# Attention probabilities transposed by the DMA engines in place of TensorE

### What does this kernel compute?

```python
scores = (jnp.einsum('bshd,bthd->bhst', q_nope, k_nope) + jnp.einsum('bshd,btd->bhst', q_pe, k_pe)) * scale
scores = jnp.where(causal[None, None], scores, jnp.finfo(scores.dtype).min)
probs = jax.nn.softmax(scores, axis=-1)
out = jnp.einsum('bhst,bthd->bshd', probs, v).reshape(b, s, NH * V_DIM)
return out @ wo.T
...
x = x + s * g      # s: attention, g: silu(base linear + LoRA experts)
```

### What was edited?

The probabilities stay in rows when they are split. ScalarE writes the f16 high half and VectorE the f16 low half next to it in one buffer `PQ` of twice the step's width. SyncE transposes both halves with one DMA transpose per step into one of eight buffers `PT`. TensorE no longer transposes probabilities; its latent products take `PT` as stationary tiles and run four steps behind instead of two. The split of step n+1 is done in step n. SyncE's program is unrolled instead of looped, some start-up buffers move to make room, and the output transposes and the normalisation of a block come one step later.

```diff
+LAG = 4
+NPT = 8
...
-    if s % 8 == 5 and OPI * it + s // 8 >= 1:
+    if s % 8 == 6 and OPI * it + s // 8 >= 1:
         out.append(("OT", OPI * it + s // 8 - 1))
...
-        Ph = [sb(f"probsTh{i}", [P, S], f16) for i in range(4)]
-        Pl = [sb(f"probsTl{i}", [P, S], f16) for i in range(4)]
+        PQ = [sb(f"probsHL{i}", [P, 2 * S], f16) for i in range(4)]
...
+        PT = [sb(f"probsT{i}", [P, 2 * NQ, P], f16) for i in range(NPT)]
...
+            def transpose_probs(n):
+
+                w = (n % NQ + 1) * P
+                sp.wait_ge(s_pl, n + 1)
+                if n >= NPT:
+                    sp.wait_ge(s_PV, n - NPT + 1)
+                sp.dma_start_transpose(PT[n % NPT][:, 0:2 * w // P, :], PQ[n % 4][:, 0:2 * w]).then_inc(s_pt[n % NPT], 16)
+
+            def step(k, s):
+                if SPI * k + s + 1 < NN:
+                    transpose_probs(SPI * k + s + 1)
                 for kind, p in fillers(k, s):
                     if kind == "q":
-                        swap(it, p)
+                        swap(k, p)
...
-            def transposes(it, n):
-                pe.wait_ge(s_exp, W(it, n + 1, SPI))
-                if n >= 2:
-                    pe.wait_ge(s_pl, W(it, n - 1, SPI))
-                for k in range(n % NQ + 1):
-                    mm = pe.transpose(tBank[n % 2][:, k * P:(k + 1) * P], Pr[n % 4][:, k * P:(k + 1) * P], ident[:, :])
-                mm.then_inc(s_T, 1)
-
             def times_latents(it, n):
...
-                pe.wait_ge(s_pl, W(it, n + 1, SPI))
+                pe.wait_ge(s_pt[n % NPT], W(it, 16 * (n // NPT + 1), 16 * SPI // NPT))
...
-                    for a, c in ((Ph, ch), (Ph, cl), (Pl, ch)):
-                        mm = pe.matmul(dst, a[n % 4][:, k * P:(k + 1) * P], c[:, b * NQ + k, :],
+                    for a, c in ((k, ch), (k, cl), (qt + 1 + k, ch)):
+                        mm = pe.matmul(dst, PT[n % NPT][:, a, :], c[:, b * NQ + k, :],
                                        start=(m == 0), stop=(m == last))
...
-                transposes(it, n)
                 if n + 2 < NN:
                     scores(it, n + 2)
                 for kind, i in fillers(k, s):
                     fill[kind](it, i)
-                if n >= 2:
-                    times_latents(it, n - 2)
+                if n >= LAG:
+                    times_latents(it, n - LAG)
...
-                act.activation(Ph[n % 4][:, 0:w], tBank[n % 2][:, 0:w], ACT.Copy, scale=PS).then_inc(s_ph, 1)
+                act.activation(PQ[n % 4][:, 0:w], Pr[n % 4][:, 0:w], ACT.Copy, scale=PS).then_inc(s_ph, 1)
...
-                high_probs(it, n)
+                if n + 1 < NN:
+                    high_probs(it, n + 1)
...
-                dve.scalar_tensor_tensor(out=Pl[n % 4][:, 0:w], in0=tBank[n % 2][:, 0:w], scalar=PS,
-                                         in1=Ph[n % 4][:, 0:w], op0=ALU.mult, op1=ALU.subtract).then_inc(s_pl, 1)
+                dve.scalar_tensor_tensor(out=PQ[n % 4][:, w:2 * w], in0=Pr[n % 4][:, 0:w], scalar=PS,
+                                         in1=PQ[n % 4][:, 0:w], op0=ALU.mult, op1=ALU.subtract).then_inc(s_pl, 1)
```

More of the change, by code:

```diff
@@ L130, in attention_kernel @@
         SQ = sb("SQ", [P, S])
[L131 to L134, removed]
         kvcol = sb("kvcol", [P, 1])
@@ L154, in attention_kernel @@
         hwT = sb("hwT", [P, NT, P])
+        hw = gate[:, NT - 2:NT, :].rearrange("p a (t c) -> p (a t) c", t=4)
         w1raw = Wbuf[:, 0:KD * C1].rearrange("p (k c) -> p k c", k=KD)
@@ L192, in attention_kernel @@
         s_S, s_max, s_exp = sem("scores"), sem("row_max"), sem("row_exp")
-        s_T, s_ph, s_pl = sem("probsT"), sem("probsT_high"), sem("probsT_low")
+        s_ph, s_pl = sem("probs_high"), sem("probs_low")
+        s_pt = [sem(f"probs_transposed{i}") for i in range(NPT)]
         s_PV, s_ri, s_o = sem("latent_out"), sem("row_sums_inverted"), sem("latent_out_normed")
@@ L233, in attention_kernel @@
         kvw_s = st("kvw_s", [P, KL])
-        hw = st("hw", [P, NT, NE * R])
+        CK, SK = st("CK", [P, NQ, ROPE]), st("SK", [P, NQ, ROPE])
+        qwb, kvwb = st("qwb", [P, QL]), st("kvwb", [P, KL])
         start_ctx.close()
@@ L295, in swap @@
                 sp.dma_start(qs[i][KL + 1:P:2, :], q32[i][KL:P:2, :]).then_inc(s_sw[i], 16)
-            def step(it, k, s):
+            def transpose_probs(n):
[7 more added lines that the diff above has]
+                    transpose_probs(SPI * k + s + 1)
                 for kind, p in fillers(k, s):
                     if kind == "q":
-                        swap(it, p)
+                        swap(k, p)
                 for kind, p in fillers(k, s - 3) if s >= 3 else ():
                     if kind in ("A", "M") and p + 2 < NP:
-                        sp.wait_ge(s_drained, W(it, DR[kind, p], DPI))
+                        sp.wait_ge(s_drained, DR[kind, p])
                         if kind == "A":
[L306 to L312, removed]
+                            sp.wait_ge(s_wr, p + 1)
+                        load(k, p, p + 2, 0 if kind == "A" else 1)
+            transpose_probs(0)
+            for k in range(NI):
                 for s in range(SPI):
[L314 to L317, removed]
+                    step(k, s)
             sp.wait_ge(s_drained, DR["M", NP - 1])
@@ L563, in _ @@
                 step(NI - 1, NI - 1, s)
-            for n in (NN - 2, NN - 1):
-                kind, i = DRAIN[n - NN + 2]
-                fill[kind](0, i)
+            for n in range(NN - LAG, NN):
+                if n >= NN - 2:
+                    kind, i = DRAIN[n - NN + 2]
+                    fill[kind](0, i)
                 times_latents(0, n)
@@ L659, in high_probs @@
                 w = (n % NQ + 1) * P
-                act.wait_ge(s_T, W(it, n + 1, SPI))
+                act.wait_ge(s_exp, W(it, n + 1, SPI))
                 if n >= 4:
-                    act.wait_ge(s_PV, W(it, n - 3, SPI))
-                act.activation(Ph[n % 4][:, 0:w], tBank[n % 2][:, 0:w], ACT.Copy, scale=PS).then_inc(s_ph, 1)
+                    act.wait_ge(s_pt[(n - 4) % NPT], W(it, 16 * ((n - 4) // NPT + 1), 16 * SPI // NPT))
+                act.activation(PQ[n % 4][:, 0:w], Pr[n % 4][:, 0:w], ACT.Copy, scale=PS).then_inc(s_ph, 1)
             def high_wb(i):
@@ L723, in _ @@
             exps(0, 1)
+            high_probs(0, 0)
             for s in range(SPI):
@@ L1031, in row_max @@
                 dve.wait_ge(s_S, W(it, n + 1, SPI))
-                if n >= 4:
-                    dve.wait_ge(s_T, W(it, n - 3, SPI))
                 dve.tensor_tensor_reduce(Pr[n % 4][:, 0:w], sBank[n % 2][:, 0:w], mask[:, S - w:S], -1.0, 3e38,
@@ L1058, in step @@
                     drain(it, item)
-                low_probs(it, n)
-                if s % 8 == 3 and n > 8:
+                if n + 1 < NN:
+                    low_probs(it, n + 1)
+                if s % 8 == 4 and n > 8:
                     normalise_block(it, OPI * k + s // 8 - 1)
@@ L1067, in _ @@
             drain_base(3)
+            low_probs(0, 0)
             for s in range(SPI):
```

### What did one profiled run look like?

One profiled execution on the slowest core, in us unless ns is written; L12 is line 12 of the kernel. 1 busy time (PEld: TensorE's weight loads), 2 busy tenths in 40 slices (PEclk: granted clock), 3 DMA queues, 4 the chain that ended last, 5 costly groups with the idle time before them and its releaser, 6 DMA issues.

```text
span 572.6 us, 14134 instructions
## 1 busy us (share of the span) xinstructions
PE 537.8 (94%) x4624; PEld 430.1 (75%) x4624; DVE 400.6 (70%) x1155; ACT 385.3 (67%) x1050; POOL 370.7 (65%) x317
## 2 busy tenths in 40 slices
PE   4888899999999999999999999999999999999854
PEld 3766777877887878778877887788878887888643
DVE  6987674487666766676667767766676667766877
ACT  3533674478567866787578767876688668866750
POOL 0646475467747775777757865786678667874365
PEclk9999999999999999999999999999999999999998
DMA  8530010032102320131013100320033002200043
GB/s 283 183 115 1 10 52 10 11 93 61 52 19 58 97 50 10 50 110 50 10 50 101 51 18 18 105 79 18 9 93 76 33 18 60 61 19 21 1 147 148
DMA packets 16019, 35.12 MB, mean 61 GB/s; under 512 B 3376, under 2 KB 4016, under 8 KB 15856
## 3 DMA queue, kind: packets, MB, share of 16 engines
q1 hardware_dynamic: 15552, 33.70, 20.1%
q10 hardware_dynamic: 432, 1.00, 0.5%
HBM read 24.60 MB, written 2.10 MB: 47 GB/s over the span
## 4 chain that ended last, share of the span: by engine, by line
PE 82%; DVE 11%; issue 3%; ACT 2%; DMA 1%; POOL 0%; SPq 0%; ACTq 0%; POOLq 0%
PE bank L483 20%; PE bank L430 14%; PE bank L492 13%; PE bank L402 13%; PE bank L505 10%; PE bank L411 3%; PE bank L387 2%; PE bank L419 2%; PE bank L446 2%; PE bank L467 1%; PE bank L351 1%; DVE probs L1034 1%; DVE acc L1084 1%; DMA xin<-in_x 1%; DVE probsTl L1041 1%
## 5 line engine op out<-in xcount | busy, mean ns | idle before, releaser
L1034 DVE CUSTOM_DVE_ANT_0 probs<-bank,mask 128x128 f32<-128x128 f32 (+3 forms) x256 | 124.5, 487 | 122.1 <-PE bank L483 119.8
L654 ACT ACTIVATE probs<-probs,nmax 128x128 f32<-128x128 f32 (+3 forms) x256 | 143.8, 562 | 86.2 <-DVE nmax L1034 84.8
L791 POOL TENSOR_TENSOR ql<-q,qh 128x512 fp32r<-128x512 f32 x64 | 82.6, 1291 | 134.9 <-ACT qh L647 134.0
L663 ACT ACTIVATE probsTh<-bank 128x128 f16<-128x128 f32 (+3 forms) x256 | 109.2, 426 | 36.4 <-PE bank L492 33.6
L1041 DVE SCALAR_TENSOR_TENSOR probsTl<-bank,probsTh 128x128 f16<-128x128 f32 (+3 forms) x256 | 124.2, 485 | 9.5 <-ACT probsTh L663 7.9
L492 PE MATMUL bank<-ident,probs 128*128 128x128 f32 x640 | 120.6, 287 | 6.1 <-DVE probsTl L1041 2.9
L505 PEld LDWEIGHTS bank<-ch,probsTh 128*128 128x128 f16 x640 | 58.1, 98 | 57.5 <-issue 40.3
L483 PE MATMUL bank<-kTh,qh 128*128 128x128 f32 (+3 forms) x256 | 100.9, 394 | 0.0
L505 PE MATMUL bank<-ch,probsTh 128*128 128x64 f16 x640 | 84.9, 196 | 0.0
L765 POOL TENSOR_TENSOR q<-q,CQ 64x512 f32<-64x512 f32 x61 | 78.2, 1282 | 9.6 <-POOL QWl L755 2.7
L505 PE MATMUL bank<-ch,probsTl 128*128 128x64 f16 x640 | 83.0, 193 | 0.0
(11 more groups left out here) (135 smaller groups left out, 1077.9 us busy)
## 6 DMA issues: line engine op xcount, KB each, us to landing
Wbuf<-in_wp SPq DMA_DIRECT2D x16, 576.0 KB, 4.0
qs<-q SPq DMA_DIRECT2D x122, 64.0 KB, 2.0
Wbuf<-in_wp SPq DMA_DIRECT2D x16, 448.0 KB, 3.6
xin<-in_x SPq DMA_DIRECT2D x8, 256.0 KB, 4.8
Wbuf<-in_x SPq DMA_DIRECT2D x1, 2048.0 KB, 9.0
out<-acc SPq DMA_DIRECT2D x8, 256.0 KB, 2.0
Wbuf<-in_wb SPq DMA_DIRECT2D x1, 1024.0 KB, 8.5
Wbuf<-in_w ACTq DMA_DIRECT2D x2, 456.0 KB, 5.3
```

What stands on the lines that cost most here:

```text
L654: act.activation(Pr[n % 4][:, 0:w], Pr[n % 4][:, 0:w], ACT.Exp, bias=nmax[:, n % 8:n % 8 + 1], scale=-1.0, accum_out=sums[:, (u // 2) % 4, ...
L663: act.activation(Ph[n % 4][:, 0:w], tBank[n % 2][:, 0:w], ACT.Copy, scale=PS).then_inc(s_ph, 1)
L791: pool.tensor_tensor(ql[u % 4][:, :], q32[u % 2][:, :], qh[u % 4][:, :].bitcast(f32), ALU.subtract)\
L1034: dve.tensor_tensor_reduce(Pr[n % 4][:, 0:w], sBank[n % 2][:, 0:w], mask[:, S - w:S], -1.0, 3e38, ALU.add, ALU.min, nmax[:, n % 8:n % 8 + ...
```

### What were the times without the change?

| what | before |
|---|---|
| median of three runs | 576.15 us |
| profiled execution, own time | 574.41 us |
| its span | 572.6 us |
| TensorE (PE) busy | 537.8 us, 94% |
| VectorE (DVE) busy | 400.6 us, 70% |
| ScalarE (ACT) busy | 385.3 us, 67% |
| GpSimd (POOL) busy | 370.7 us, 65% |
| bytes moved by DMA | 35.12 MB, mean 61 GB/s |
| granted TensorE clock, mean | 0.997 |

### What happened to the run time?

Change in run time: +6.1%.

The kernel after takes 610.98 us (610.71 to 612.73, 4 runs) against 576.2 us: the ratio is 1.0608 (95% interval 1.0587 to 1.0629). It is 35 us slower, where 64 us less were forecast. The profiled execution has a span of 608.9 us.

What follows compares the result with a forecast made beforehand. The prediction took TensorE to bound the 256 steps: 576 us, less 74 us of transposes taken off it, plus 10 us for new waits and a longer drain, gave 512 us, with a range of 498 to 630 us.

Steps and rivals of the forecast that it cites:

- the changed split of the probabilities: ScalarE's copy and VectorE's subtraction stay about the same size, reading SBUF instead of PSUM; no time was added for them.
- The saving of 74 us: TensorE's f32 probability transposes, 120.6 us busy, count by their 13% share of the 572.6 us chain: 74 us.
- The 10 us for new waits: 10 us added for waits that become visible once TensorE is faster, and for the longer drain at the end.
- let them fit in the steps: A DMA transpose per step, estimated 0.7 to 1.1 us, fits steps of about 1.6 us; lag hides about 6 us.
- The rival of the prediction: Transposes at half the weight loads' rate or worse: 72 GB/s, 2.3 us a step, 665 us; slower had chance 0.35.
- the stated range: For the whole kernel, 498 to 630 us around 512 us, because no row shows a DMA transpose.
- the 42 MB of added traffic: Over the 256 steps, DMA transposes of both f16 halves move 164 KB each, 42 MB in all.
- the room for delayed swaps: GpSimd waits 134.0 us for ScalarE, about 2 us per unit, so a swap delayed behind a transpose has some room.

### Why was the prediction wrong?

The prediction of 512 us took 74 us of transposes off TensorE, put the changed split of the probabilities at nothing, and added 10 us of new waits. The kernel took 611.0 us: 99 us above the forecast, and 35 us above the kernel before.

- **The main cause of the slowdown: the split moved from PSUM to SBUF.** The prediction said that ScalarE's copy and VectorE's subtraction "stay as instructions of about the same size; they only read SBUF instead of PSUM". That step failed: a term put at nothing cost 21.6 to 25 us. After the change the subtraction that makes the low half has both inputs in SBUF. Beside a GpSimd instruction it then took 680 to 1,177 ns, by width; where GpSimd was idle it took 283 to 688 ns, as before. Its mean went from 485 to 827 ns, and VectorE had 87 us more work. Changing only that operand in the kernel before, with TensorE's transposes kept, raised 576.3 to 601.4 us. Writing the exponentials to PSUM in the kernel after, so that the subtraction reads PSUM again, lowered 611.0 to 589.4 us and the subtraction to 486 ns; ScalarE's exponentials and split copies also became 26 and 30 ns shorter there. Whether the time is lost through the late low half or through GpSimd's rotary operations, which the same overlap slowed from 1,282 to 1,528 ns, was not separated.
- **The saving of 74 us did not show in full.** It was the transposes' share of the chain that ended last. TensorE's busy time fell only from 537.8 to 513.2 us, by 24.6 us. It fell by 37.9 us with the DMA transposes left out and the split on PSUM, and by 49.7 us (to 488.1) with query products and high query halves a step earlier as well. In the kernel before, other matmuls run beside the transposes for all but 26.1 of their 120.6 us (worked out from starts and modelled ends), so taking them out frees less than their share of the chain. A lower clock takes back some of it: TensorE ran 69.0 us of the span after at 1.2 GHz, the lower of its two levels, against 5.6 us before. How much that costs was not separated. It does not explain the 21.6 us of the split, for with the exponentials in PSUM 68.3 us still ran at 1.2 GHz.
- **The 10 us for new waits was too small.** TensorE's idle time rose from 34.8 to 95.7 us. With no DMA transposes at all and the split back on PSUM it was still 64.3 us, and the kernel took 568.1 us. There TensorE waits most for the low half of a query, which passes through a query product, a copy, a swap and four GpSimd operations two units ahead. Copying the high query half earlier took that wait from 20.1 to 4.3 us and left the kernel at 570.0 us, as the wait for row maxima rose from 4.7 to 16.5 us in its place; so it is not the bound by itself. Query products and high halves a step earlier gave 555.8 us, with waits for row maxima (14.1 us), rope weights (10.0 us) and normalised outputs (8.3 us) left. That TensorE alone would reach the 502 us of 576 less 74 was never shown.
- **The DMA transposes are neither free nor the main cause.** The prediction let them fit in the steps, at an estimated 0.7 to 1.1 us each. The data moved at about that pace: the packets of SyncE's queue took 20.1% of 16 engines' span before and 60.0% after, by estimate 0.98 us more per transpose. But SyncE spends 1.2 us on issuing one (median), and it lands 2.9 us after issue. Leaving them out of the changed kernel gained only 5.5 us (611.0 to 605.5), with the slow subtraction still there; with the split on PSUM it gained 21.3 us (589.4 to 568.1), with the schedule mended as well 19.8 us (575.6 to 555.8). Whether late landings act at TensorE or at ScalarE's wait for a free buffer stays open.
- **The sum of the miss.** Taken away in this order, the split accounts for 21.6 us and the DMA transposes for 21.3 us of the 99 us. About 56 us are left at 568.1 us: 36 us of TensorE's saving that did not show in its busy time, and 20 us of idle time beyond the 10 us that were added.
- **The rival of the prediction was the wrong one.** It made the kernel slower by transposes at 72 GB/s, 2.3 us each and 665 us in all; 164 KB in 0.98 us are 167 GB/s, an estimate. That the time lies in the stated range, on the slower side, is luck: the range was widened for the transposes' rate, and the slowdown came from the split.
- **What held:** the 42 MB of added traffic (77.06 less 35.12 MB), and the room for delayed swaps. They do get delayed behind transposes, 1.74 us after the query's copy in place of 0.03, but issuing them first, alone, left the time at 612.9 us.

### What carries over to other kernels?

When an operand moves from PSUM to SBUF, cost the instruction anew: look whether it then has two SBUF inputs and what GpSimd does at that time. A share of the chain that ended last is not yet a saving: see how much of it runs beside other work of the same engine. Before subtracting it from the time, follow the other engines' loops and note how much waiting is left in each; here the loop over the queries, 14.92 us per two units, had about 2.5 us of waiting left, against 2.3 us to be saved. Take suspected costs away one by one and also together: the transposes were worth 5.5 us or 21 us, depending on what else was still in the way.

### What did the hardware show that was not expected?

- A VectorE subtraction with both inputs in SBUF took 1.35 us on 128 x 384 beside a GpSimd operation, and 0.56 us with one input in PSUM beside the same operation; its end came 0.41 us after GpSimd's. The Trainium skill, page "SBUF — State Buffer", section "Who interferes with whom", says that a VectorE instruction with two SBUF inputs contends with a GpSimd instruction that reads SBUF; its section "SBUF: two separate sides" says that whichever comes second waits for the whole instruction of the other. The trace agrees: subtractions that started during a GpSimd instruction ended 0.15, 0.28, 0.42 and 0.55 us after it for 128 to 512 keys (medians), about 0.13 us less than each takes alone. Over the kernel, the means rose from 485 to 827 ns for VectorE and from 1,282 to 1,528 ns for GpSimd's add. The added DMA traffic is not needed for it: with no DMA transposes the subtraction took 882 ns.
- The issue of a DMA transpose on SyncE took 1.19 us (median) for 128 keys and 1.23 us for 512, four times the data, in the kernel after; the shortest landings were 2.3 and 3.0 us (worked out by width from the issue rows). By an estimate from these, one SyncE program can hardly issue a transpose, its share of swaps (1.2 us a unit) and loads in less than 1.5 us a step: 4 x 1.2 + 1.2 = 6.0 us a unit.
- With exponentials in PSUM, swaps first, and query products and high halves a step earlier (575.6 us), a weight load issued at 134.40 us landed at 140.56. The two transposes issued behind it at 135.07 and 136.33 landed at 140.86 and 141.45, 5.8 and 5.1 us later. With the loads on another engine's queue such landings still took up to 6.4 us.
- TensorE's mean granted clock over the span fell from 0.997 to 0.945 of 2.4 GHz, in a kernel that keeps it busy 84% of the time in place of 94%; it was 0.83 in the 30 us from 510 us, where TensorE was busy 24.1 of 30 us. One of the query products took 446 in place of 415 ns on average.
